# Attention scores in fp32 on four row groups of TensorE instead of stacked bf16 pieces

## The edit

Q and k stay in fp32. Head `h` now sits in row group `h % 4` (32 rows, of which its 8 depths and, in row 31, the maximum of q's side against -1 on k's side are used; the others are zero), with four heads side by side in the free dimension. Each head's scores are matmuls on its row group alone; `scores_max` takes heads in the order `h ^ 2`, so that it and `scores` are on different groups, and the two are issued alternately, 256 columns at a time (512 for the maxima of the cross attention). The splitting on GpSimd and the staging in HBM go; DMAs copy from SBUF to SBUF, four per operand and four for the maxima. The pipeline leads by four steps instead of five. In the plain attention, bias and scale of q and k move from VectorE to ScalarE.

```diff
-PIECES = 3
-STACK = PIECES * PIECES * AD
-M_ROWS = PIECES
+ROWS = 32
+SLOTS = P // ROWS
+M_ROW = ROWS - 1
...
+            o = (h % SLOTS) * ROWS + d * (AH // SLOTS) + h // SLOTS
+            depth[o] = d
...
+    N_READ = NQK * SLOTS
+    MR = AH * J
     qs, ks = e.a_qs, (e.a_ks_cross if cross else e.a_ks)
+    place = lambda h: (slice((h % SLOTS) * ROWS, (h % SLOTS) * ROWS + M_ROW), h // SLOTS)
+    place_m = lambda h: (slice((h % SLOTS) * ROWS, (h % SLOTS + 1) * ROWS), h // SLOTS)
+    max_col = lambda h: ((h % SLOTS) * (AH // SLOTS) + h // SLOTS) * J
...
-    PIPE = (base - 5, base + NB + 1, *LOOPED, 4)
-
-    def split(pool, src, parts, left, done, count, last):
-
-        for c in range(PIECES):
-            now = src if c == 0 else left(c - 1)
-            if c:
-                pool.wait_ge(done, count + 2 * c)
-            alone(pool, e)
-            nc.gpsimd.tensor_copy(parts(c), now).then_inc(done if c + 1 < PIECES else last, 1)
-            if c + 1 < PIECES:
-                pool.wait_ge(done, count + 2 * c + 1)
-                nc.gpsimd.tensor_tensor(left(c), now, parts(c), ALU.subtract).then_inc(done, 1)
...
-        def scores_max(b, u4, h, m):
+        def scores_max(b, u4, h, m, t):
             k = b * NUN + h * UH + m
-            after(eng, max_done, k + 1 - BACK[h * UH + m])
-            if h == 0 and m == 0:
+            rows, g = place(h ^ 2)
+            if t == 0:
+                after(eng, max_done, k + 1 - BACK[h * UH + m])
+            if t == 0 and h == 0 and m == 0:
                 eng.wait_ge(stacked, (b + 1) * (16 * N_READ))
                 if cross:
-                    eng.wait_ge(kv_stacked, 16 * PIECES * PIECES)
+                    eng.wait_ge(kv_stacked, 16 * SLOTS)
             dst = bank[SQ[TURN[h * UH + m]]]
             if cross:
-                x = nc.tensor.matmul(dst[:, :], qs[0:STACK, u4, h, m * P:(m + 1) * P], ks[0:STACK, h, :], start=True, stop=True)
+                nc.tensor.matmul(dst[:, :], qs[rows, u4, g, m * P:(m + 1) * P], ks[rows, g, :], start=True, stop=True).then_inc(sq_ps, 1)
             else:
-                for t in range(J):
-                    x = nc.tensor.matmul(dst[:, t * T:(t + 1) * T], qs[0:STACK, u4, h, t * P:(t + 1) * P], ks[0:STACK, u4, h, :], start=True, stop=True)
-            x.then_inc(sq_ps, 1)
-
-        def scores(b, u4, h, m):
+                x = nc.tensor.matmul(dst[:, t * T:(t + 1) * T], qs[rows, u4, g, t * P:(t + 1) * P], ks[rows, u4, g, :], start=True, stop=True)
+                if t == J - 1:
+                    x.then_inc(sq_ps, 1)
+
+        def scores(b, u4, h, m, t):
             k = b * NUN + h * UH + m
-            after(eng, exp_done, k - 1)
-            if h == 0 and m == 0:
-                eng.wait_ge(mstack, (b + 1) * 16)
+            rows, g = place_m(h)
+            if t == 0:
+                after(eng, exp_done, k - 1)
+            if t == 0 and h == 0 and m == 0:
+                eng.wait_ge(mstack, (b + 1) * (16 * SLOTS))
                 if cross:
                     eng.wait_ge(kv_k, 1)
-                    eng.wait_ge(kv_v, 1)
-            for t in range(2):
-                c = (2 * m + t) * P
-                kk = ks[0:STACK + M_ROWS, h, c:c + P] if cross else ks[0:STACK + M_ROWS, u4, h, c:c + P]
-                x = nc.tensor.matmul(bank[ST + (h * UH + m) % 2][:, t * T:(t + 1) * T], kk, qs[0:STACK + M_ROWS, u4, h, :], start=True, stop=True)
-            x.then_inc(st_ps, 1)
+                    eng.wait_ge(kv_v, 2)
+            c = (2 * m + t) * P
+            kk = ks[rows, g, c:c + P] if cross else ks[rows, u4, g, c:c + P]
+            x = nc.tensor.matmul(bank[ST + (h * UH + m) % 2][:, t * T:(t + 1) * T], kk, qs[rows, u4, g, :], start=True, stop=True)
+            if t == 1:
+                x.then_inc(st_ps, 1)
...
-                    if live(s + 2):
-                        scores_max(s + 2, (par + 2) % 4, h, m)
-                    if live(s):
-                        scores(s, par, h, m)
+                    for t in range(2):
+                        if live(s + 2) and (t == 0 or not cross):
+                            scores_max(s + 2, (par + 2) % 4, h, m, t)
+                        if live(s):
+                            scores(s, par, h, m, t)
...
-                    eng.wait_ge(msplit, s + 2)
+                    eng.wait_ge(max_done, (s + 2) * NUN)
                     after(eng, out_done, s - 1)
-                    nc.tensor.transpose(e.bank_b16[T_BANK][0:MR, 0:P], e.a_mpart[:, v1, :, :].rearrange("p c g -> p (c g)"), e.identb).then_inc(mrow_ps, 1)
+                    nc.tensor.transpose(bank[T_BANK][0:MR, 0:P], e.a_max[:, v1, :], e.ident).then_inc(mrow_ps, 1)
...
-                    after(eng, mwrote, (s + 1) * 16)
-                    nc.scalar.activation(e.a_mrow[0:MR, :], e.bank_b16[T_BANK][0:MR, 0:P], ACT.Copy).then_inc(mrow_done, 1)
-                if cross and h == at["operand"][0] + 1 and live(s + 4):
-                    b = s + 4
-                    eng.wait_ge(qk_ps, b + 1)
-                    after(eng, split_done, b - 1)
-                    nc.scalar.activation(e.a_qk[:, u, 0, :], bank[Q_BANK][:, 0:T], ACT.Relu, bias=e.bias_col[:, C_CQS:C_CQS + 1], scale=A_SCALE).then_inc(qk_read, 1)
+                    after(eng, mstack, (s + 1) * (16 * SLOTS))
+                    nc.scalar.activation(e.a_mrow[0:MR, :], bank[T_BANK][0:MR, 0:P], ACT.Copy).then_inc(mrow_done, 1)
+                if not rope and h - 1 in at["operand"] and live(s + 3):
+                    b, i = s + 3, at["operand"].index(h - 1)
+                    eng.wait_ge(qk_ps, b * NQK + i + 1)
+                    after(eng, stacked, (b - 1) * (16 * N_READ))
+                    bias = (C_CQS if cross else C_AQS, C_AK)[i]
+                    nc.scalar.activation(e.a_qk[:, v1, i, :], bank[Q_BANK][:, 0:T], ACT.Relu if cross else ACT.Identity, bias=e.bias_col[:, bias:bias + 1],
+                                         scale=(A_SCALE, 1.0)[i]).then_inc(qk_read, 1)
...
-            if live(s + 1):
-                b = s + 1
-                count = b * (N_STEP + 1)
-                eng.wait_ge(max_done, (b + 1) * NUN)
-                after(eng, mrow_ps, b - 1)
-                after(eng, msplit, b)
-                alone(eng, e)
-                nc.gpsimd.tensor_scalar(e.a_mneg[:, :], e.a_max[:, v1, :], -1.0, 0.0, ALU.mult, ALU.add).then_inc(mpart, 1)
-                eng.wait_ge(mpart, count + 1)
-                split(eng, e.a_mneg[:, :], lambda c: e.a_mpart[:, v1, c, :], lambda c: e.a_mleft[:, c, :], mpart, count + 1, msplit)
...
-                    split(eng, e.a_qk[:, u, i, :], lambda c: e.a_part[:, u, i, c, :], lambda c: e.a_left[:, c, :], part, k * N_STEP, split_done)
...
-            if live(s + 3):
-                b, q4 = s + 3, (par + 3) % 4
-                eng.wait_ge(wrote, (b + 1) * (16 * NQK))
-                after(eng, stacked, b * (16 * N_READ))
-                after(eng, sq_ps, (b - 1) * NUN + 1)
-                after(eng, st_ps, (b - 3) * NUN)
-                for r in range(PIECES):
-                    eng.dma_start(qs[r * PIECES * AD:(r + 1) * PIECES * AD, q4, :, :].rearrange("x h t -> x (h t)"),
-                                  e.bounce[v1, 0].rearrange("c (d h) t -> (c d) (h t)", h=AH)).then_inc(stacked, 16)
-                    if not cross:
-                        for c in range(PIECES):
-                            k0 = (r * PIECES + c) * AD
-                            eng.dma_start(ks[k0:k0 + AD, q4, :, :].rearrange("d h t -> d (h t)"), e.bounce[v1, 1, r].rearrange("(d h) t -> d (h t)", h=AH)).then_inc(stacked, 16)
             if live(s + 1):
                 b = s + 1
                 eng.wait_ge(mrow_done, b + 1)
-                after(eng, mstack, b * 16)
-                eng.dma_start(e.bounce_m, e.a_mrow[0:MR, :]).then_inc(mwrote, 16)
-                eng.wait_ge(mwrote, (b + 1) * 16)
-                eng.dma_start(qs[STACK:STACK + M_ROWS, (par + 1) % 4, :, :].rearrange("c h t -> c (h t)"),
-                              e.bounce_m.rearrange("(c g) q -> c (g q)", c=PIECES)).then_inc(mstack, 16)
-            if live(s + 4):
-                b = s + 4
-                for i in range(NQK):
-                    eng.wait_ge(split_done, b * NQK + i + 1)
-                    eng.dma_start(e.bounce[u, i].rearrange("c p t -> p c t"), e.a_part[:, u, i, :, :]).then_inc(wrote, 16)
+                after(eng, mstack, b * (16 * SLOTS))
+                per = MR // SLOTS
+                for i in range(SLOTS):
+                    eng.dma_start(qs[i * ROWS + M_ROW:i * ROWS + M_ROW + 1, (par + 1) % 4, :, :].rearrange("c g t -> c (g t)"),
+                                  e.a_mrow[i * per:(i + 1) * per, :]).then_inc(mstack, 16)
+            if live(s + 3):
+                b, q4 = s + 3, (par + 3) % 4
+                for x in range(NQK):
+                    eng.wait_ge(qk_done, b * NQK + x + 1)
+                    if x == 0:
```

(118 more changed lines are left out.)

41 lines of the change are left out of this document (10 added, 31 removed).

## The computation

```python
q, k, v = (split_heads(x @ w.T + b) for w, b in projections)   # 16 heads of 8; rope on q and k in the first attention
attn = softmax(einsum('bhqd,bhkd->bhqk', q, k) * 8 ** -0.5)
out  = einsum('bhqk,bhkd->bhqd', attn, v)                      # then out @ wo.T + bo, but not in the cross attention
```

## Where the time went without the edit

| what | value |
|---|---|
| median of 3 runs | 4012.26 us (4009.45 to 4013.9) |
| profiled execution, its own time | 4016.89 us |
| span of the profile | 4015.0 us |
| TensorE matmul busy | 3756.2 us (94%) |
| VectorE / ScalarE / GpSimd busy | 2971.7 / 2183.1 / 1544.1 us |
| mean granted TensorE clock | 0.947 of full speed |
| scores for the exponentials, L1094 | 4096 matmul records, idle before them 45.8 us, of which 39.6 us ended by the DMA from `bounce_m` |
| scores for the maxima, L1080 and L1077 | 2048 and 1024 records, mean 290 and 402 ns |
| maxima on VectorE, L1276 and L1274 | 1024 each, mean 681 and 686 ns |
| exponentials on ScalarE, L1204 | 2048, mean 597 ns |

### Its profile

How to read it: one execution, slowest core, us unless ns; L and a number is a source line. 1 busy time by engine, 2 the same in 40 slices (tenths; PEclk the granted TensorE clock), 3 DMA queues, 4 the chain that set the end, 5 groups by cost and what they waited for, 6 DMA issues and landing times.

```text
span 4015.0 us, 94371 instructions
## 1 busy us (share of the span) xinstructions
PE 3756.2 (94%) x28272; PEld 2542.4 (63%) x28272; DVE 2971.7 (74%) x7803; ACT 2183.1 (54%) x4713; POOL 1544.1 (38%) x2997
## 2 busy tenths in 40 slices
PE   6999999799997999998999799999879999999998
PEld 4777777698884656556888655555563444444438
DVE  3777777588876888865888677788548888888855
ACT  4666666333322666664333156666643777777775
POOL 2344344365444555533444444444252122112106
PEclk8999999799996999988999889999986999999999
DMA  4111111122214444431222244444111111111101
GB/s 128 54 42 53 53 42 53 43 78 81 84 64 89 90 93 93 89 67 54 85 84 82 68 94 89 92 95 97 22 25 40 33 34 29 33 34 32 31 9 42
DMA packets 129908, 251.06 MB, mean 63 GB/s; under 512 B 25333, under 2 KB 105117, under 8 KB 105501
## 3 DMA queue, kind: packets, MB, share of 16 engines
q1 hardware_dynamic: 125380, 245.77, 23.8%
q10 hardware_dynamic: 4288, 2.24, 0.2%
HBM read 208.75 MB, written 39.19 MB: 62 GB/s over the span
## 4 chain that ended last, share of the span: by engine, by line
PE 57%; DMA 13%; DVE 4%; issue 3%; SPq 1%; ACT 1%; POOL 1%; DVEq 0%; ACTq 0%; POOLq 0%
PE bank L642 12%; PE bank L1109 10%; DMA bounce_m<-arena 9%; PE bank L1094 9%; PE bank L1077 6%; PE bank L653 6%; PE bank L1080 3%; DMA arena<-bounce_m 2%; PE bank L1154 2%; DVE arena L1274 1%; PE bank L1173 1%; DMA bounce<-arena 1%; SPq L1392 1%; PE bank L228 1%; PE bank L1142 1%
## 5 line engine op out<-in xcount | busy, mean ns | idle before, releaser
L1204 ACT ACTIVATE arena<-bank 128x512 f32<-128x512 f32 x2048 | 1155.4, 597 | 631.5 <-PE bank L1094 604.8
L1276 DVE TENSOR_REDUCE arena<-bank 128x2 f32<-128x512 f32 x1024 | 683.4, 681 | 254.5 <-PE bank L1080 238.9
L1094 PE MATMUL bank<-arena 75*128 75x256 bf16 x4096 | 798.7, 277 | 45.8 <-DMA arena<-bounce_m 39.6
L1274 DVE TENSOR_REDUCE arena<-bank 128x1 f32<-128x512 f32 x1024 | 663.8, 686 | 158.4 <-PE bank L1077 149.5
L1109 PE MATMUL bank<-arena 128*32 128x256 f32 x8192 | 659.4, 398 | 3.3 <-ACT arena L1212 2.8
L642 PE MATMUL bank<-arena,w 128*128 128x256 f32 x2304 | 567.2, 386 | 5.5 <-POOL arena L813 4.1
L1094 PEld LDWEIGHTS bank<-arena 75*128 75x128 bf16 x4096 | 387.7, 99 | 265.5 <-ACT arena L1204 59.1
L193 POOL TENSOR_TENSOR ln_rstd<-ln_var,neg_half 128x2 f32<-128x2 f32 x256 | 179.3, 700 | 800.3 <-DVE ln_var L188 796.9
L696 ACT ACTIVATE arena<-bank 128x512 f32<-128x512 f32 (+1 forms) x320 | 177.9, 556 | 564.1 <-PE bank L642 529.4
L642 PEld LDWEIGHTS bank<-arena,w 128*128 128x128 f32 x2304 | 416.1, 192 | 62.0 <-issue 7.9
L1080 PE MATMUL bank<-arena 72*128 72x256 bf16 x2048 | 416.6, 290 | 34.0 <-DMA arena<-bounce 27.9
(11 more groups left out here) (159 smaller groups left out, 5841.0 us busy)
## 6 DMA issues: line engine op xcount, KB each, us to landing
arena<-bounce_s SPq DMA_DIRECT2D x64, 1024.0 KB, 4.7
arena<-bounce SPq DMA_DIRECT2D x288, 192.0 KB
arena<-bounce SPq DMA_DIRECT2D x576, 64.0 KB
arena<-bounce_f SPq DMA_DIRECT2D x32, 1024.0 KB, 4.6
bounce<-arena SPq DMA_DIRECT2D x160, 192.0 KB, 2.1
x_res<-L_attn_a_x SPq DMA_DIRECT2D x4, 1024.0 KB, 9.8
out<-x_res SPq DMA_DIRECT2D x32, 128.0 KB, 1.7
bounce_m<-arena SPq DMA_DIRECT2D x96, 24.0 KB, 7.8
```

What stands on the lines that cost most here:

```text
L1094: x = nc.tensor.matmul(bank[ST + (h * UH + m) % 2][:, t * T:(t + 1) * T], kk, qs[0:STACK + M_ROWS, u4, h, :], start=True, stop=True)
L1204: nc.scalar.activation(weights[:, w0:w0 + 2, :].rearrange("p t q -> p (t q)"), bank[ST + (h * UH + m) % 2][:, :], ACT.Exp).then_inc(exp_do ...
L1274: o = nc.vector.tensor_reduce(e.a_max[:, u, h * J + m:h * J + m + 1], src[:, :], X, ALU.max)
L1276: o = nc.vector.tensor_reduce(e.a_max[:, u, h * J:(h + 1) * J], src[:, :].rearrange("p (t k) -> p t k", k=T), X, ALU.max)
```

## Timing with the edit

Slower: a run takes 25.6% more time than it did.

The changed kernel takes 5033.12 us (median of 4 runs, 5028.52 to 5047.27) against 4010.86 us before: 1.2555 times as long, 95% interval 1.2527 to 1.2583, so it is slower by 1,022 us. The profiled execution took 5028.52 us, its span is 5026.6 us. The kernel before was timed again beside the experiments, at 4005 and 4013 us; their ratios are taken against these.

A forecast was written before the change was run, and what follows sets the result against it. The prediction took TensorE to pace the attention stages, with fp32 scores making it dearer: 4,012 + 1,020 for the units - 80 for shorter fills, waits and slack, about 4,950 us, range 4,550 to 5,400 us.

The forecast's parts named there:

- The main cause, as forecast: Attention stages: TensorE sets the pace, and an fp32 unit takes 0.95 us against 0.44 us in bf16.
- Two row groups at a time: Score matmuls issued A, B, A, B: the third finds its group busy, so two overlap; a unit takes 0.95 us.
- no overlap: Score matmuls: if row groups did not overlap at all, the kernel would end near 6,500 us; no separate chance given.
- The term for the units: Attention scores: 0.5 us more for each of 2,048 units, about +1,020 us.
- The step that failed: Outside the unit cost: 80 us gained from shorter fills, waits for the row of maxima and cross-loop slack.
- The rival of a faster kernel: Attention scores: four row groups overlap across neighbouring heads, a unit costs 0.43 us, kernel about 3,950 us; chance of faster 0.08.

## Review

### Why the prediction was right, and which terms were off

The prediction was 4,950 us, slower by 938 us, because TensorE paces the attentions and fp32 scores on two row groups at a time would need 0.95 us per unit instead of 0.44 us. The measured loss is 1,022 us, to 5,033 us.

**The main cause, as forecast: fp32 scores take longer on TensorE, which sets the pace.** A unit (1,024 columns of scores for maxima and exponentials) takes 0.86 us in the cross attention without a break and 0.96 us after 128-row work, against 0.44 us before. TensorE's busy time grew by 1,043 us, and the exponentials' wait for scores from 605 to 1,578 us. With the same layout, order and DMAs but bf16 operands (q, k and maxima rounded once) the unit took 0.23 us at full clock and the kernel 4,187 us, which is 846 us less; it stayed 176 us above the kernel before, with 1,375 us at half clock instead of 430 us.

**Two row groups at a time: right in the cross attention, not in the self-attentions.** The prediction reasoned that in the order A, B, A, B of two row groups the third matmul waits for its own group, so two run at a time. In the cross attention, where two units in a row use the same head and so the same groups, they do: with both kinds of matmul put on one group a unit took 3.41 us at half clock, the serial time, and the kernel 10,129 us (the 6,500 us that the prediction named for no overlap left out the clock). In the self-attentions the next head is on groups C and D, and its matmuls started ahead of those that waited for A and B: four started within about 30 ns, and two units took 1.09 us. The Trainium skill, "TensorE: Matmul & The Clock Gate", section "Measured speedup vs the span model", counts about 4 ns of issue overhead for each tile; here the four start 6 to 20 ns apart.

**The term for the units was a little high.** Taken were 0.5 us more for each of 2,048 units, 1,020 us. By the steady windows the cross attention gave 16.7 us an item, 0.52 us a unit, as taken, but the self-attentions only 6.7 us an item, 0.42 us a unit, where neighbouring heads overlap on four groups. Together 966 us.

**The step that failed is what lies outside the steady part: taken as a gain of 80 us, measured as a loss of 56 us.** The credit was given for shorter fills, for waits on the row of maxima and for slack in the cross loop. Much of it came: the idle time of TensorE ahead of the scores for the exponentials fell from 45.8 to 2.5 us, and by the profiled executions the time before, between and behind the three attentions (from the first matmul for the maxima to the last for the scores of each) fell by some 60 us, from 1,938 to 1,877 us (by itself the start of the first attention differs by 12 us among runs with this layout). But no term stood for the ends of the cross attention, in which only one kind of score matmul is live. From first to last score matmul that stage grew from 902 to 1,547 us, by 645 us, of which the steady items explain 534. Its fill took 83 instead of 41 us and its drain 153 instead of 45 us, both at half clock though TensorE was busy throughout. With an unread matmul on a second row group in those items the clock was 0.81 and 1.00, fill and drain took 60 and 85 us, and the kernel 4,920 us, 113 us less. The two errors of the sum, 54 us too much for units and 136 us too little outside them, cancel in part, which is luck, and leave the miss of about 83 us.

**The rival of a faster kernel, with four groups at once at 3,950 us,** supposed that a unit would then cost 0.43 us as before. Four groups at once did occur in the self-attentions, but a pair of units took 1.09 us even so, 0.55 us each, single heads took 1.1 us, and the cross attention ran two at a time. With the heads issued in pairs on four groups the self-attention items fell from 24.4 to 23.0 us and from 23.9 to 21.4 us and the kernel took 4,928 us. It stays open what four groups would give in the cross attention.

**What the prediction did not see is how near the clock is to falling.** It gave the zero rows no term, neither cost nor gain. With the matmuls for the maxima over the 8 useful rows instead of 31, the clock was at half for 4,324 us instead of 597 us and the kernel took 6,659 us. Covering whole row groups thus saves about 1,630 us in this kernel.

### What to carry to other kernels

Before exact fp32 matmuls replace bf16 pieces, compare stream time by columns: here fp32 took four times a bf16 matmul per column, two row groups at a time gave back only a factor of two, and rows left out of a matmul saved nothing. Put neighbouring matmuls on different row groups, and read from the timeline how many really run together: the order of issue alone misled, since matmuls on free groups started ahead of earlier ones that waited for theirs. Where matmuls cover few rows, look at the granted clock in fills and drains as well as in the steady loop, for a busy TensorE can sit at half speed.

### What the runs showed of the hardware that was not expected

- In these kernels the granted clock followed the rows that matmuls cover, not only the time in which TensorE is busy. At 1,000 of 1,000 us busy it stayed at 0.50 (1.2 of 2.4 GHz) when a matmul over 8 rows ran beside one over 32, and it was 1.00 over 1,000 us when both covered a row group. The Trainium skill, "TensorE: Matmul & The Clock Gate", Part 1, says that the gate is set by "how busy the PE has been recently"; by that rule a TensorE that is always busy would run at full clock, here it ran at half, and the measurement decides.
- In bf16 the same two row groups kept the clock only in part: 1.00 in one stretch of the cross attention and 0.50 in the next (69 exponentials in 50 us, then 172 in 200 us), with the same loop in both. fp32 had 1.00 over 1,000 us of that attention. Why the two types differ was not tried.
- Four fp32 matmuls on four row groups started within 20 ns of one another, and eight took 1.07 us. In the changed kernel, whose order is A, B, A, B, C, D, C, D, the matmuls on C and D started at 1502.20 and 1502.21 us, with the first on A and B (1502.18 us) and ahead of the second ones on A and B (1502.71 us; the records at 1502.50 us are the second halves of the first four). So a matmul that waits for its row group did not hold back later ones on free groups. How far ahead this reaches was not measured.
